# A pipelined loop of one core: a new order and new lags for the pieces of all five engines

## The diff under test

Every engine's list in the first loop is put in another order, and most lags change. A pair now goes through in 10 passes beyond its first, and 12 passes instead of 16 are written out ahead of the loop. The scaled inputs `s0`, `s1`, `s2` get two copies each. The instructions of a pair, their shapes and operands are the same. The core of the diff:

```diff
-    s0 = sb("s0", [128, 3, 2, J])
-    s1 = sb("s1", [128, 3, 2, J])
-    s2 = sb("s2", [128, 2, 2, J])
+    s0 = sb("s0", [128, 2, 3, 2, J])
+    s1 = sb("s1", [128, 2, 3, 2, J])
+    s2 = sb("s2", [128, 2, 2, 2, J])
...
-            each_pair(pool, 7, body, 4, 16)
+            each_pair(pool, 6, body, 4, 12)
...
-                if live(1):
+                if live(3):
-                    after(dve, s["var2"], t)
+                    after(dve, s["var2"], t - 2)
+                    after(dve, s["normed2"], t - 4)
                     for g in range(2):
-                        i = dve.scalar_tensor_tensor(out=s2[:, :, g], in0=y2[:, (par - 1) % 2][:, :, g], scalar=mv[:, 2, (par - 1) % 2, g, 0:1],
+                        i = dve.scalar_tensor_tensor(out=s2[:, (par - 3) % 2, :, g], in0=y2[:, (par - 3) % 2][:, :, g], scalar=mv[:, 2, (par - 3) % 2, g, 0:1],
                                                      in1=ln1[:, 0], op0=ALU.subtract, op1=ALU.mult)
                     i.then_inc(s["scaled2"], 1)
...
-            each_pair(pe, 11, body, 4, 16)
+            each_pair(pe, 10, body, 4, 12)
```

More of the change, by code:

```diff
@@ L355, in body @@
             def body(t, par, live):
+                if live(4):
+                    after(pool, s["x_turned"], t - 4)
+                    counted(pool, xh_n, ready, s["var4"], s["rstd4"])
+                    for k in range(2):
+                        i = pool.tensor_scalar(xh[:, k, 0:D], hcur[:, (par - 4) % 2, k], amv[:, (par - 4) % 2, k, 0:1], arstd[:, (par - 4) % 2, k:k + 1], ALU.subtract, ALU.mult)
+                    i.then_inc(s["xh"], 1)
+                if live(5):
+                    after(pool, s["dist1"], t - 4)
+                    after(pool, s["recip1"], t - 4)
+                    for k, (e, n) in enumerate(zip(parts(Dd[:, (par - 5) % 2]), (HALF, T))):
+                        i = pool.tensor_tensor(e, e, spread(rT[:, (par - 5) % 2, 8 * k:8 * k + 8], n), ALU.mult)
+                    i.then_inc(s["d_ready"], 1)
+                if live(2):
+                    after(pool, s["normed1"], t - 1)
+                    after(pool, s["conv2"], t - 3)
+                    pool.tensor_tensor(cd2[:, (par - 2) % 2], cin2[:, (par - 2) % 2, 0:3:2], cin2[:, (par - 2) % 2, 1].unsqueeze(1).to_broadcast([128, 2, 2, J + 4]), ALU.subtract).then_inc(s["cd2"], 1)
+                if live(1):
+                    after(pool, s["normed0"], t)
+                    after(pool, s["conv1"], t - 2)
+                    pool.tensor_tensor(cd1[:, (par - 1) % 2], cin1[:, (par - 1) % 2, 0:3:2], cin1[:, (par - 1) % 2, 1].unsqueeze(1).to_broadcast([128, 2, 2, J + 4]), ALU.subtract).then_inc(s["cd1"], 1)
+                if live(4):
+                    after(pool, s["h_tok"], t - 3)
+                    pool.tensor_tensor(h_all[:, bass.ds(t - 4, 1)].rearrange("p u s d -> p (u s) d"), hcur[:, (par - 4) % 2], unit[:], ALU.mult).then_inc(s["h_kept"], 1)
                 if live(3):
@@ L370, in body @@
[L370 to L381, removed]
@@ L392, in body @@
[L392 to L396, removed]
-            each_pair(pool, 7, body, 4, 16)
+                if live(6):
+                    after(pool, s["max2"], t - 5)
+                    for k, (e, n) in enumerate(zip(parts(Dd[:, (par - 6) % 2]), (HALF, T))):
+                        i = pool.tensor_tensor(e, e, spread(mx[:, (par - 6) % 2, 1, 8 * k:8 * k + 8], n), ALU.subtract)
+                    i.then_inc(s["x2"], 1)
@@ L399, in _ @@
+                if live(4):
+                    after(pool, s["max1"], t - 3)
+                    after(pool, s["scanned"], t - 4)
+                    for k, (x, e, n) in enumerate(zip(parts(Ss[:, (par - 4) % 2]), parts(E1[:]), (HALF, T))):
+                        i = pool.tensor_tensor(e, x, spread(mx[:, (par - 4) % 2, 0, 8 * k:8 * k + 8], n), ALU.subtract)
+                    i.then_inc(s["x1"], 1)
+            each_pair(pool, 6, body, 4, 12)
         @block.vector
@@ L417, in body @@
                     i.then_inc(s["var0"], 1)
[L418 to L421, removed]
+                if live(3):
+                    after(dve, s["act2"], t - 2)
+                    after(dve, s["rstd2"], t - 4)
                     for g in range(2):
-                        i = dve.scalar_tensor_tensor(out=cin3[:, (par - 2) % 2, :, g, 2:2 + J], in0=s2[:, :, g], scalar=rstd[:, 2, (par - 2) % 2, g:g + 1],
+                        i = dve.bn_stats(stats[:, (par - 3) % 2, 2, g], y2[:, (par - 3) % 2, :, g])
+                    i.then_inc(s["stats2"], 1)
+                    dve.wait_ge(ready, 1)
+                    after(dve, s['stats2'], t - 2)
+                    for g in range(2):
+                        i = dve.bn_aggr(mv[:, 2, (par - 3) % 2, g], stats[:, (par - 3) % 2, 2, g])
+                    i.then_inc(s["var2"], 1)
@@ new lines, in body @@
+                if live(6):
+                    after(dve, s["eff"], t - 5)
+                    dve.scalar_tensor_tensor(out=Dd[:, (par - 6) % 2], in0=Dd[:, (par - 6) % 2], scalar=1e-5, in1=Ss[:, (par - 6) % 2], op0=ALU.max, op1=ALU.mult).then_inc(s["s2"], 1)
+                if live(3):
+                    after(dve, s["var2"], t - 2)
+                    after(dve, s["normed2"], t - 4)
+                    for g in range(2):
+                        i = dve.scalar_tensor_tensor(out=s2[:, (par - 3) % 2, :, g], in0=y2[:, (par - 3) % 2][:, :, g], scalar=mv[:, 2, (par - 3) % 2, g, 0:1],
+                                                     in1=ln1[:, 0], op0=ALU.subtract, op1=ALU.mult)
+                    i.then_inc(s["scaled2"], 1)
@@ L424, in body @@
+                if live(3):
+                    after(dve, s["scaled2"], t - 2)
+                    after(dve, s["rstd2"], t - 2)
+                    after(dve, s["conv3"], t - 4)
+                    for g in range(2):
+                        i = dve.scalar_tensor_tensor(out=cin3[:, (par - 3) % 2, :, g, 2:2 + J], in0=s2[:, (par - 3) % 2, :, g], scalar=rstd[:, 2, (par - 3) % 2, g:g + 1],
                                                      in1=ln1[:, 1], op0=ALU.mult, op1=ALU.add)
                     i.then_inc(s["normed2"], 1)
+                if live(5):
+                    after(dve, s["e1"], t - 4)
+                    dve.tensor_tensor_scan(R[:, 0:SA][:, ::-1], cont[:, ::-1], E1[:, ::-1], 0.0, ALU.mult, ALU.add).then_inc(s["scanned"], 1)
@@ new lines, in body @@
+                if live(4):
+                    after(dve, s["low"], t - 3)
+                    for k in range(2):
+                        i = dve.bn_stats(ast[:, (par - 4) % 2, 2 + k], X[:, 64 * k:64 * k + 64])
+                    i.then_inc(s["stats5"], 1)
+                    dve.wait_ge(ready, 1)
+                    after(dve, s["stats5"], t - 3)
+                    for k in range(2):
+                        i = dve.bn_aggr(amv[:, (par - 4) % 2, 2 + k], ast[:, (par - 4) % 2, 2 + k])
+                    i.then_inc(s["var5"], 1)
@@ new lines, in body @@
+                if live(5):
+                    after(dve, s["scanned"], t - 4)
+                    after(dve, s["d_ready"], t - 6)
+                    after(dve, s["p_ready"], t - 6)
+                    for k, ap in enumerate(parts(R)):
+                        i = dve.reciprocal(rT[:, (par - 5) % 2, 8 * k:8 * k + 8], ap[:, :, 0])
+                    i.then_inc(s["recip1"], 1)
+                    dve.tensor_tensor(Dd[:, (par - 5) % 2], R[:, 1:SA + 1], posg[:], ALU.mult).then_inc(s["dist1"], 1)
@@ new lines, in body @@
+                if live(2):
+                    after(dve, s["rc1"], t - 1)
+                    dve.tensor_tensor(c1[:, 0:2], c1[:, 0:2], rc1[:, (par - 2) % 2].unsqueeze(1).to_broadcast([128, 2, 2, J]), ALU.add).then_inc(s["sum1"], 1)
+                if live(4):
+                    after(dve, s["rstd5"], t - 3)
+                    after(dve, s["hid_turned"], t - 4)
+                    for k in range(2):
+                        i = dve.tensor_scalar(hidn[:, k, 0:D], X[:, 64 * k:64 * k + 64], amv[:, (par - 4) % 2, 2 + k, 0:1], arstd[:, (par - 4) % 2, 2 + k:3 + k], ALU.subtract, ALU.mult)
+                    i.then_inc(s["hid"], 1)
@@ new lines, in body @@
+                if live(2):
+                    after(dve, s["act1"], t - 1)
+                    after(dve, s["rstd1"], t - 3)
+                    for g in range(2):
+                        i = dve.bn_stats(stats[:, (par - 2) % 2, 1, g], y1[:, (par - 2) % 2, :, g])
+                    i.then_inc(s["stats1"], 1)
+                    dve.wait_ge(ready, 1)
+                    after(dve, s['stats1'], t - 1)
+                    for g in range(2):
+                        i = dve.bn_aggr(mv[:, 1, (par - 2) % 2, g], stats[:, (par - 2) % 2, 1, g])
+                    i.then_inc(s["var1"], 1)
@@ new lines, in body @@
+                if live(2):
+                    after(dve, s["var1"], t - 1)
+                    after(dve, s["normed1"], t - 3)
+                    for g in range(2):
```

(210 more changed lines are left out.)

370 lines of the change are left out of this document (80 added, 290 removed).

## What the kernel has to compute

```python
# tokeniser: three convolutions, each behind a layer norm, then a norm and a projection
h = layernorm(x);  h = relu(conv2d(h, w1))      # 3 -> 3 columns, 5 taps
h = layernorm(h);  h = relu(conv2d(h, w2))      # 3 -> 2 columns
h = layernorm(h);  h = relu(conv2d(h, w3))      # 2 halves of 128 channels
h = layernorm(res) @ out_w + out_b              # 64 numbers a token
# attention over 256 tokens (2 samples), 8 heads of 8, causal
low = conv1d(norm(h));  hid = layernorm(low + beta**2 * (x - low) + x)
q, k, v = hid @ qw, hid @ kw, hid @ vw
scores = q @ k / sqrt(8)
p = softmax(scores);  dist = sqrt(clip((p.sum() - cumsum(p)) * pos, 0))
scores = scores * clip(exp(-gamma * dist), 1e-5, 1e5)
out = (softmax(scores) @ v) @ out_w + out_b;  h = h + out
```

## Where the time went without the edit

| | before |
|---|---|
| median of 3 runs | 2996.69 us (2995.72 to 2998.16) |
| the profiled execution's time, its span | 3001.54 us, 2999.7 us |
| busy, whole span: TensorE, VectorE, ScalarE, GpSimd | 2782.0 (93%), 2429.2 (81%), 1843.9 (61%), 1599.7 us (53%) |
| granted TensorE clock, mean of the span | 0.92 |
| busy between 750 and 1500 us: TensorE, VectorE | 730.84, 688.15 us of 750 |

### Its profile

How to read it: one execution, slowest core, us unless ns; L and a number is a source line. 1 busy time by engine, 2 the same in 40 slices (tenths; PEclk the granted TensorE clock), 3 DMA queues, 4 the chain that set the end, 5 groups by cost and what they waited for, 6 DMA issues and landing times. The chain is left out here.

```text
span 2999.7 us, 75874 instructions
## 1 busy us (share of the span) xinstructions
PE 2782.0 (93%) x25744; PEld 2464.9 (82%) x25808; DVE 2429.2 (81%) x7464; ACT 1843.9 (61%) x4357; POOL 1599.7 (53%) x2012
## 2 busy tenths in 40 slices
PE   4989999999999999999999987489999999999998
PEld 4878999988998998999899966378777777777786
DVE  3679999999999998998999974278877787777884
ACT  1356666666666666656666664267776777776773
POOL 1356665566656655655665573245545545545442
PEclk9999999999999999999999975589999999999997
DMA  2000000000000000000000000100000000000000
GB/s 88 12 9 9 7 10 10 9 7 10 9 9 7 9 9 10 7 9 9 9 7 9 1 1 1 38 4 14 15 12 13 14 11 14 14 11 14 11 14 18
DMA packets 51761, 37.14 MB, mean 12 GB/s; under 512 B 23574, under 2 KB 50456, under 8 KB 51352
## 3 DMA queue, kind: packets, MB, share of 16 engines
q1 hardware_dynamic: 51480, 33.40, 4.3%
HBM read 29.18 MB, written 4.19 MB: 11 GB/s over the span
## 5 line engine op out<-in xcount | busy, mean ns | idle before, releaser
L360 POOL TENSOR_SCALAR ta_resn<-ta_y,ta_mv_t,ta_rstd_t 128x128 f32<-128x128 f32 x128 | 151.0, 1188 | 564.2 <-ACT ta_rstd_t L637 564.2
L374 POOL TENSOR_TENSOR ta_Dd<-ta_Dd,ta_rT 128x512 f32<-128x512 f32 (+1 forms) x128 | 260.5, 2054 | 13.1 <-DVE ta_Dd L491 13.1
L390 POOL TENSOR_TENSOR ta_E<-ta_Ss,ta_mx 128x512 f32<-128x512 f32 (+1 forms) x128 | 185.5, 1471 | 127.0 <-DVE ta_mx L540 127.0
L470 DVE TENSOR_TENSOR_SCAN ta_R<-ta_cont,ta_E 128x1536 f32<-128x1536 f32 x64 | 216.4, 3382 | 6.0 <-ACT ta_E L612 6.0
L1031 POOL TENSOR_SCALAR ly_tok<-ly_hcur,ly_mv,ly_rstd 128x64 f32<-128x64 f32 x128 | 78.3, 622 | 244.3 <-ACT ly_rstd L1264 244.3
L844 PE MATMUL psum<-ta_cin,ta_w 128*128 128x256 f32 x640 | 193.8, 384 | 10.9 <-DVE ta_cin L515 10.9
L395 POOL TENSOR_TENSOR ta_Dd<-ta_Dd,ta_mx 128x512 f32<-128x512 f32 (+1 forms) x128 | 188.3, 1492 | 12.2 <-DVE ta_mx L559 12.2
L684 ACT ACTIVATE ta_Ss<-psum 128x1536 f32<-128x1536 f32 x64 | 92.9, 1451 | 151.4 <-PE psum L814 151.4
L737 PE MATMUL psum<-ta_cin,ta_w 128*128 128x128 f32 x1280 | 169.3, 289 | 2.5 <-DVE ta_cin L423 2.5
L737 PEld LDWEIGHTS psum<-ta_cin,ta_w 128*128 128x128 f32 x1280 | 157.4, 201 | 6.8 <-DVE ta_cin L423 2.7
L826 PE MATMUL psum<-ta_cd,ta_w 128*128 128x128 f32 x1280 | 158.4, 278 | 0.0
(11 more groups left out here) (303 smaller groups left out, 9084.5 us busy)
## 6 DMA issues: line engine op xcount, KB each, us to landing
ta_xin<-in_x_dram SPq DMA_DIRECT2D x64, 192.0 KB, 2.6
ly_wsel<-in_r_wr_dram SPq DMA_DIRECT2D x64, 129.0 KB, 2.1
out_dram<-ly_fin SPq DMA_DIRECT2D x128, 32.0 KB, 2.0
ta_w<-in_w_dram SPq DMA_DIRECT2D x1, 1280.0 KB
ta_w<-in_w_dram SPq DMA_DIRECT2D x1, 960.0 KB
ta_posg<-in_c_pos_dram SPq DMA_DIRECT2D x1, 768.0 KB
ta_cont<-in_c_cont_dram SPq DMA_DIRECT2D x1, 768.0 KB
ta_w<-in_w_dram SPq DMA_DIRECT2D x1, 640.0 KB
```

Source lines behind the costliest of these rows:

```text
L360: i = pool.tensor_scalar(resn[:, (par - 3) % 2, g], y3[:, (par - 3) % 2, g].rearrange("p h j -> p (h j)"), mv[:, 3, (par - 3) % 2, g, 0:1] ...
L374: i = pool.tensor_tensor(e, e, spread(rT[:, (par - 6) % 2, 8 * k:8 * k + 8], n), ALU.mult)
L390: i = pool.tensor_tensor(e, x, spread(mx[:, (par - 5) % 2, 0, 8 * k:8 * k + 8], n), ALU.subtract)
L470: dve.tensor_tensor_scan(R[:, 0:SA][:, ::-1], cont[:, ::-1], E1[:, ::-1], 0.0, ALU.mult, ALU.add).then_inc(s["scanned"], 1)
```

## Timing with the edit

Change in run time: +3.8%.

The changed kernel takes 3112.43 us (median; 3102.47 to 3121.85) against 2996.81 us beside it: 1.0385 times the time, interval 1.035 to 1.0421. All of it lies in the first loop, whose first and last matmuls stand 1963.1 us apart against 1844.0 before (from the trace's instruction times); the second loop is untouched.

The account below looks back on a forecast made before the run. It took TensorE to bound the first loop, busy 26.84 of 27 us a pass. 15 us saved at the ends, a few microseconds of idle and a small share of the clock made about -20 us: 2977 us, range 2915 to 3030.

Parts of the forecast that it names:

- TensorE bounds the loop, and VectorE's contention is off the path: First loop: TensorE busy 26.84 of 27 us a pass; shortening VectorE by itself worth at most 0.16 us a pass.
- The relief forecast for it: VectorE's scalings in the first loop, stretched beside GpSimd: 3.1 us a pass shorter, two of each a pair.
- TensorE's list has the same instructions and was packed, so it stays packed: TensorE in the first loop: same instructions, already packed, so only the 0.16 us a pass it idles could be gained.
- The strongest way to slower: Attention within one lag's passes instead of two; TensorE waiting 0.8 us in each of 60 passes gives about 3030 us; slower 0.27.
- the attention's shorter chain through four engines: From normed tokens to the first exponent's input, within the passes of one lag (4) where it had two.
- the ring: Attention's path over all four engines in turn, normed tokens to first exponent's input; TensorE might wait 0.8 us a pass.
- The fall of the clock stays, perhaps shrinks: TensorE's once-a-pass fall to 0.50 in the small matmuls, costing about 1.6 us a pass; shrinking given a third or less.
- The ends give back 15 us: First loop's ends: 75 passes become 74, an edge pass being worth less than a full one; 15 us saved.

## Looking back

### Why the prediction was wrong

It forecast 2977 us and faster; the kernel took 3112.

*TensorE bounds the loop, and VectorE's contention is off the path: right for the kernel before.* VectorE's work fell from 825.84 us in 900 us (25.2 us in a pass of 27.45) to 705.68 (23.2 in a pass of 29.60), and bought nothing. The relief forecast for it, 3.1 us a pass, was too high: it measured 2.0, as the change stretched other scalings, the second norm's from 410 to 802 ns.

*TensorE's list has the same instructions and was packed, so it stays packed: this is the step that failed.* Packed was a property of the old order. In the new one a pass took 1.46 us more at equal clock (27.24 us against 25.78, each less half of the time at a granted clock of 0.50). TensorE idled for 0.82 us of that, and was busy for some 0.6 us longer with the same matmuls. Nearly all of that idle time is one wait, and what makes it is the main cause of the slowdown: GpSimd's normed tokens stand beside VectorE's two-input product over 1536 columns. One of the two operations that make them takes up to 2352 ns instead of 580, the product itself keeps its 1752 ns (1732 where it was moved behind the scan), and TensorE's transposes wait for the tokens, 22.7 us in the 900 us from 600 to 1500 us. With that product alone moved behind VectorE's scan, the tokens took 645 ns on average instead of 1203, the wait was gone, and the kernel took 3034.49 us: 1.0112 times the time before, where the change had 1.0385. That is 2.7 of the 3.9 per cent, nearly half of it through the clock, as told below. With the tokens left long and only their transposes put 3.35 us later in TensorE's list, the wait was gone too, and the kernel took 3042.50 us. The change did take the overlap away where it had been most visible, on VectorE's scalings, which TensorE didn't wait for, and put one where TensorE waits.

The Trainium skill, on the page "SBUF — State Buffer", in the section "Who interferes with whom", says that a VectorE instruction with two inputs in SBUF contends with a GpSimd instruction that reads SBUF. In its section "Summary: rules for kernel authors" it says that the one that comes second blocks until the first is done. The trace agrees for the tokens: an operation of 2352 ns began 0.19 us after the product and ended 0.81 us after the product's end, and 2352 - 580 = 1772 ns is about the product's 1.73 us. The product, which began 0.21 us ahead of the end of the other token operation, took no longer for that.

*The strongest way to slower was named with the right ring and about the right size, and given 0.27.* The prediction put 0.8 us a pass on the attention's shorter chain through four engines; the one wait measured 22.7 / 31 = 0.73 us. No duration stood behind the 0.8 us, so that it came near is luck, and 0.73 us is a third of the 2.15 us by which a pass grew; the forecast of 3030 us for this way held neither the longer busy time nor the longer fall of the clock. What it didn't see is what lengthens the ring. All pieces of it could be put in order from the new lists: the first difference and the normed tokens follow each other on GpSimd, and VectorE starts its product two pieces after the statistics that release the tokens. That was to be read before the chances were given.

*The fall of the clock stays, perhaps shrinks: the term was mis-sized.* It stayed, and the time at a granted clock of 0.50 grew from 3.33 to 4.71 us a pass, 0.69 us of lost time. Moving the product cut it to 3.41 as well, so the 78 us that came back are made of both, 0.76 us a pass at equal clock and 0.65 through the clock. But it isn't bound to the wait: with the product and the transposes both moved there was no wait for the tokens and 4.21 us at 0.50; with only the output projection's four matmuls moved the wait stayed at 22.9 us, the time at 0.50 fell to 4.13 and the kernel took 3090.46 us. Why the clock stays low longer in one order than in another is left open.

*The ends give back 15 us: it points the right way.* The first loop's 64 pairs make 64 full passes' worth of work. Taking 64 x 27.45 us out of its 1844.0 us, and 64 x 29.60 out of 1963.1, leaves 87.2 and 68.7 us for the ends: 18.5 us less.

Without the main cause, the kernel is still 1.1 per cent slower than before, and a pass of it is 0.70 us longer at equal clock. That is no idle time: with the product moved TensorE idled for 17.56 us in 900, less than the 24.26 before. In a pass between two seams of the loop it was busy for 27.45 of 27.48 us, where the kernel before had 26.84 of 27.00 at the same mean clock of 0.94. So the forecast was wrong in a second way: the same matmuls are not the same busy time in another order. Which pieces take longer, and why, no run tested; this stays open.

### What to carry to other kernels

A packed engine is packed in its order only: before reordering several engines' lists, write down the ring that leads from a piece of the bounding engine through the others back to it, with the durations of its members, and see what stands beside each. A conflict between two engines is worth moving only if a member of such a ring pays for it, and it must not be moved onto one. A whole pass in which the clock didn't fall, with its busy time beside its length, tells waits, busy time and clock apart without a run.

### What the runs showed of the hardware

TensorE's granted clock fell to 0.50 while TensorE was busy nearly all the time, in most passes once. In the changed kernel each of its falls between 400 and 1650 us began near the end of the matmuls of 18 and 36 columns, from 0.1 us ahead of it to 2.2 us behind it. The time there went from 2.28 to 4.71 us a pass over seven kernels with the same matmuls, in four orders of TensorE's list; with that list unchanged and only VectorE's product moved, it fell from 4.71 to 3.41 us. Time given back by the clock wasn't all kept: with 1.13 us a pass less at 0.50 (2.28 against 3.41) the pass became 0.18 us shorter, because TensorE came to its next wait earlier: it waited for VectorE's sum of the tokens for 20.5 us in 900, which it hadn't before that move. The runs of the changed kernel spread by 0.6% (3102.47 to 3121.85 us), and its slower ones had the lower mean clock (0.912 at a span of 3119.9 us, 0.920 at 3100.5).
